# Nine instead of eight of every 26 tiles of a pair gathered by TensorE, and a later index load

**Trace summary.** How to read it: one execution, slowest core, us unless ns; L and a number is a source line. 1 busy time by engine, 2 the same in 40 slices (tenths; PEclk the granted TensorE clock), 3 DMA queues, 4 the chain that set the end, 5 groups by cost and what they waited for, 6 DMA issues and landing times.

```text
span 1601.9 us, 29189 instructions
## 1 busy us (share of the span) xinstructions
PE 1552.0 (97%) x10219; PEld 880.6 (55%) x10219; DVE 1009.0 (63%) x2296; ACT 143.9 (9%) x171; POOL 1223.4 (76%) x1138
## 2 busy tenths in 40 slices
PE   3999999999999999999999999999999999999994
PEld 2555555555555555555555555555555555555553
DVE  8766566666666566666666666666666666676451
ACT  5000000000000000000000000000000000011010
POOL 5777777777777777777777777777777777777774
PEclk9999999999999999999999999999999999999996
DMA  6222212222222222222222222212222222222220
GB/s 222 60 52 79 79 51 79 55 74 81 53 79 73 59 81 53 79 81 52 80 70 62 80 52 79 81 52 81 55 77 81 52 80 78 54 82 65 70 81 22
DMA packets 67082, 115.15 MB, mean 72 GB/s; under 512 B 29730, under 2 KB 32802, under 8 KB 66930
## 3 DMA queue, kind: packets, MB, share of 16 engines
q1 hardware_dynamic: 30050, 75.85, 14.4%
q0 software_dynamic: 36000, 36.94, 11.3%
q10 hardware_dynamic: 1008, 2.06, 0.4%
HBM read 111.41 MB, written 3.34 MB: 72 GB/s over the span
## 4 chain that ended last, share of the span: by engine, by line
PE 87%; POOL 7%; issue 2%; DVE 1%; ACT 1%; DMA 0%; POOLq 0%; DVEq 0%
PE ps_cand L950 75%; PE ps L380 11%; POOL gath L346 7%; ACT agg L602 1%; PE ps L418 0%; DMA src_k<-src_keys 0%; DVE row_sum L696 0%; DVE row_ssq L703 0%; ACT table_hi L596 0%; PE ps L403 0%; DVE xh L389 0%; DVE xh L712 0%; PE ps L927 0%; ACT xh L409 0%; DMA gath<-h_table,idx_pair 0%
## 5 line engine op out<-in xcount | busy, mean ns | idle before, releaser
L346 POOL DMA_INDIRECT gath<-h_table,idx_pair x1125 | 1213.2, 1078 | 349.1 <-issue 329.4
L950 PE MATMUL ps_cand<-table_hi,keyhot 128*128 128x448 f16 x3409 | 1203.8, 353 | 0.0
L950 PE MATMUL ps_cand<-table_lo,keyhot 128*128 128x448 f16 x3409 | 1202.4, 353 | 0.0
L773 DVE TENSOR_TENSOR picked<-ps_cand,cand_mask 128x448 f32<-128x448 f32 x487 | 299.0, 619 | 534.3 <-PE ps_cand L950 518.1
L950 PEld LDWEIGHTS ps_cand<-table_hi,keyhot 128*128 128x128 f16 x3409 | 333.8, 98 | 312.9 <-issue 5.4
L950 PEld LDWEIGHTS ps_cand<-table_lo,keyhot 128*128 128x128 f16 x3409 | 333.8, 98 | 300.3 <-issue 0.9
L780 DVE TENSOR_REDUCE gath<-picked 128x64 f32<-128x448 f32 x487 | 266.5, 609 | 0.0
L681 DVE TENSOR_SCALAR keyhot<-key_pair,key_iota 128x512 f16<-128x512 f16 (+2 forms) x868 | 246.8, 351 | 8.3 <-issue 8.1
L386 ACT ACTIVATE msg<-xh 128x832 f32<-128x832 f32 x124 | 111.4, 899 | 1428.5 <-DVE xh L799 1428.5
L380 PEld LDWEIGHTS ps<-onehot,msg 128*64 128x64 f32 x3224 | 199.8, 139 | 46.4 <-issue 46.4
L380 PE MATMUL ps<-onehot,msg 128*64 128x20 f32 (+1 forms) x3224 | 217.2, 217 | 0.0
(11 more groups left out here) (56 smaller groups left out, 77.4 us busy)
## 6 DMA issues: line engine op xcount, KB each, us to landing
edge_pair<-edges_t SPq DMA_DIRECT2D x62, 832.0 KB, 4.4
gath<-h_table,idx_pair POOLq DMA_INDIRECT x1125
key_pair<-key_table SPq DMA_DIRECT2D x62, 256.0 KB, 4.2
h_table<-xh SPq DMA_DIRECT2D x7, 224.0 KB, 2.0
x_b<-x_cols SPq DMA_DIRECT2D x1, 1568.0 KB
out<-x_sq SPq DMA_DIRECT2D x6, 224.0 KB, 5.5
idx_pair<-src_t SPq DMA_DIRECT2D x62, 13.0 KB, 1.7
xh<-x_rows ACTq DMA_DIRECT2D x4, 224.0 KB, 5.5
```

Source lines behind the costliest of these rows:

```text
L346: nc.gpsimd.indirect_dma_start(out=gath[u][:, r, :], out_offset=None, in_=h_table, in_offset=bass.IndirectOffsetOnAxis(ap=idx[u][:, r:r + ...
L773: nc.vector.tensor_tensor(picked[i][:, :, :], ps_cand[buf][:, 0:D * CAND].rearrange("p (d b) -> p d b", b=CAND), mask.to_broadcast([P, D, ...
L950: last = nc.tensor.matmul(bank[:, 0:D * CAND], keyhot[u % 2][:, a, i * P:(i + 1) * P], half[:, a, :, :].rearrange("p d b -> p (d b)"), sta ...
```

**Timings so far.**

- time, median of 3 runs: 1603.99 us
- time of the profiled execution: 1603.8 us
- span of the profile: 1601.9 us
- TensorE matmul (PE) busy: 1552.0 us, 97%
- VectorE (DVE) busy: 1009.0 us, 63%
- GpSimd (POOL) busy: 1223.4 us, 76%
- PE busy between 150 and 1400 us: 1250.00 of 1250.00 us, granted clock 1.00
- PE busy between 1550 and 1602 us: 30.30 of 52.00 us

**Reference program.**

```python
h = jnp.maximum(_layernorm(x, axis=-1), 0.0)
# _L0_gnn_ref(h, [src, dst], edge_attr, W1, b1, W2, b2):
msg = jax.nn.relu(h[src] + edge_attr)
agg = jax.ops.segment_sum(msg, dst, num_segments=6250)
y = jax.nn.relu((h + agg) @ W1 + b1) @ W2 + b2
out = x + y
```

**Modification.** TensorE makes 5 tiles in slots 0 and 2 and 4 tiles in slots 1 and 3, and GpSimd gathers 8 and 9. This holds for turns 1 to 27; in the first turn one slot goes from 4 to 5 tiles, and the last three turns keep their counts. `PE_MAX`, the width of the key tables, of the one-hots and of the masks, goes from 4 to 5. The indices of a pair are loaded when the sums of both chunks that had the buffer before are done, together with the edge features, and not when their gathers are done. Three tables of the prologue (`src_k`, `src_c`, `rel_0`) lie in buffers of the main loop.

```diff
-PE_TILES = (4, 4, 4, 4)
-PE_FIRST = (3, 4, 4, 4)
+PE_TILES = (5, 4, 5, 4)
+PE_FIRST = (3, 4, 5, 4)
 PE_LAST = ((4, 4, 4, 4), (3, 4, 3, 4), (3, 3, 2, 2))
 PE_MAX = max(PE_TILES)
...
-        rel_0 = sb("rel_0", [P, N_CHUNKS, TILES_PER_CHUNK], I32)
...
-        src_k = sb("src_k", [P, P * PE_MAX], I32)
...
-        src_c = sb("src_c", [P, N_CHUNKS, PE_MAX], I32)
...
+        src_k = msg[2].rearrange("p r d -> p (r d)")[:, 0:P * PE_MAX].bitcast(I32)
+        src_c = msg[1].rearrange("p r d -> p (r d)")[:, 0:N_CHUNKS * PE_MAX].bitcast(I32).rearrange(
+            "p (c r) -> p c r", r=PE_MAX)
+        rel_0 = keyhot[1][:, :, :].rearrange("p a e -> p (a e)")[:, 0:2 * N_CHUNKS * TILES_PER_CHUNK].bitcast(I32) \
+            .rearrange("p (c r) -> p c r", r=TILES_PER_CHUNK)
...
-                for u in range(h * PAIR, end):
-                    sp.wait_ge(gathered[u], 16 * pool_through(t - 1, u) if isinstance(t, int) else
-                               t * (16 * pool_tiles(1, u)) + 16 * (pool_tiles(0, u) - pool_tiles(1, u)))
+                sp.wait_ge(summed, t * SLOTS + (end - SLOTS))
                 sp.dma_start(idx_pair[h][:, :, :], src_t[:, rows, :]).then_inc(idx_loaded[h], 16)
-
-                sp.wait_ge(summed, t * SLOTS + (end - SLOTS))
                 sp.dma_start(edge_pair[h][:, :, :, :], edges_t[:, rows, :, :]).then_inc(edge_loaded[h], 16)
```

**Predicted.** The prediction took TensorE to set the pace of the main loop, with GpSimd just as full. It summed 1604 + 147 (55 tiles) - 8 (end) + 2 (prologue) = 1745 us, range 1733 to 1757 us.

**Outcome.** Change in run time: +8.2%.

The kernel takes 1736.03 us after the change, the median of 8 runs (1734.66 to 1737.41), and took 1603.86 us before it in the runs beside them. The ratio is 1.0823 with a 95% interval of 1.0811 to 1.0835. The profiled execution took 1734.69 us, its span is 1732.8 us, 130.9 us more than before. The granted clock of TensorE is 0.995 over the span (0.990 before).

The account below looks back on a forecast made before the run.

Parts of the forecast that it names:

- TensorE bounds the loop: Main loop: TensorE's chain of waits runs without a gap, 12.36 us a chunk, so TensorE sets the pace.
- each added tile costs its full 14 matmuls: Main loop: 55 more tiles on TensorE at 2.675 us each, 147 us, all of it on the path.
- the matmuls had almost nothing left to give: Main loop, TensorE: 2.675 us for one tile at a full granted clock, so the matmuls cannot get faster.
- the later index load: GpSimd, each pair: loading indices later takes away its lead but should cost nothing.
- about 4 us a pair of GpSimd's time stay free: Main loop: GpSimd's 17 gathers need 23.4 us a pair while TensorE takes 27.4 us.
- VectorE can carry a fifth mask and reduction: Main loop: VectorE waits on candidates for 420 of 1200 us, enough for the extra work.
- The gain at the end: Last three turns, counts unchanged: GpSimd enters them further ahead, counted as 8 us less.
- GpSimd's head start: Entry to the last three turns: with its spare time GpSimd comes some 9 us further ahead.
- two engines taken to be in balance: Main loop before the change: TensorE and GpSimd both full, GpSimd at 1201 us of a 1200 us window.
- The 2 us for wider tables in the prologue: Prologue: wider key tables may add 2 us.
- The rival with the greatest price: Main loop: GpSimd alone sets the pace, 34 gathers for 36 save 75 us, 1529 us; faster by over 0.2% got 0.01.

**Why the prediction was right.**

The main cause of the measured loss: TensorE sets the pace of the main loop without a gap, and the change gives it 55 tiles more to multiply. That costs 146.0 us up to turn 28 of 31. GpSimd, relieved, gives 15 us back in the last three turns, which leaves the 131 us by which the spans differ.

- That TensorE bounds the loop, and that each added tile costs its full 14 matmuls, was right. The forecast was 55 x 2.675 = 147 us; the trace shows 13.35 us in place of 10.70 us for a chunk with a fifth tile, 2.65 us, and 146.0 us in all. With half of the fifth tile's matmuls left out the kernel took 1663.8 us in place of 1736.0 us: half the columns, half the cost. A matmul took 10.70 us / 56 = 0.191 us at a granted clock of 1.00. The Trainium skill, in "TensorE: Matmul & The Clock Gate" under "Wait — 56ns, not 53.3ns?", gives the step of warm matmuls as the columns over 2.4 GHz and about 2.5 ns; for 448 columns that is an estimate of 0.189 us, and the trace agrees. By that estimate too the matmuls had almost nothing left to give.
- That the later index load, which waits for the sums of a pair and not for its gathers, would cost nothing was right. With everything of the change but the split the kernel took 1604.72 us against 1603.47 us, a ratio of 1.0009 (0.9999 to 1.0019). The reason given was that about 4 us a pair of GpSimd's time stay free. In that run it was not even needed, since GpSimd had as little idle time as before. In the changed kernel the load does hold GpSimd back, by a gap of about 5 us ahead of each pair, but there TensorE had no use for a greater lead: with about half of the gathers of the last three turns left out the changed kernel gained only 1.8 us.
- That VectorE can carry a fifth mask and reduction was right: it still waited on TensorE for 465 of 1200 us.
- The gain at the end was mis-sized: forecast 8 us, measured 15.1 us. The step that failed is GpSimd's head start, put at "some 9 us" without a working, from two engines taken to be in balance. GpSimd was the slower one at first: between 200 and 420 us it began 154 gathers, 1.43 us each, so the 9 of a chunk took 12.9 us against TensorE's 12.37 us. By turn 8 it was 9 gathers behind its count, and it stayed there. At the start of turn 28 it had 125 gathers not yet begun of which only 116 belonged to the last three turns, and after the change 111. That is 14 gathers, at about 1.34 us each (168.6 us for 126) some 19 us of head start, of which 15 reach the end; past that the end hangs on TensorE and on the last chunk's way through VectorE and ScalarE. With about half of the gathers of the last three turns left out, the kernel before lost 16.4 us and the changed kernel 1.8 us, and the difference of the two rose to 147.2 us.
- The 2 us for wider tables in the prologue were not there: TensorE's first candidate matmuls begin at 37.86 us in place of 37.73 us.
- The three errors, 1 us in the loop, 7 us at the end and 2 us in the prologue, all made the forecast too high, and together they are the 10 us between 1745 us and the 1734.7 us of the profiled execution.

The rival with the greatest price, that GpSimd alone had set the pace and 34 gathers a turn would give 1529 us, was wrong for the reason stated: TensorE had no gaps to take the tiles in.

**What to carry to other kernels.**

When two engines that share work are both full, moving work from one to the other costs its full price on the receiver, as it did here, and the relieved one's free time is worth nothing in the loop. Look for what comes back where the split changes: count the backlog of the relieved engine at the entry to that stretch (work items left against work items that belong to it), since in this kernel the backlog, not the idle time in the loop, told what the end gave back. An idle gap that stands ahead of every instruction of an engine belongs to the cost of that instruction: the page of the profile calls GpSimd 76% busy, and it was full. And a releaser in the rows is inferred: check it against what the program waits for.

**What the runs showed of the hardware.**

A gather of GpSimd took 0.94 us and 0.30 us ahead of it, 1.25 us from start to start, except at most of the times when VectorE's one-hot compare (fp16, seven instructions in a row) ran beside it. The timeline of the kernel before (start us, us, engine; idle before):

```profile
700.36 0.95 POOL L346 DMA_INDIRECT gath<-h_table,idx_pair  x1 [0.30 <-issue]
701.48 1.91 DVE L681 TENSOR_SCALAR keyhot<-key_pair,key_iota 128x512 f16<-128x512 f16 x7
701.62 2.60 POOL L346 DMA_INDIRECT gath<-h_table,idx_pair  x1 [0.30 <-issue]
...
714.50 0.95 POOL L346 DMA_INDIRECT gath<-h_table,idx_pair  x1 [0.31 <-issue]
714.82 2.24 DVE L681 TENSOR_SCALAR keyhot<-key_pair,key_iota 128x512 f16<-128x512 f16 x7 [0.38 <-issue]
```

The gather that met the compare at 701.48 us took 2.60 us; at 714.82 us it was the compare that took 2.24 us in place of 1.91. Between 200 and 420 us the kernel before had 17 such stretched gathers, 27.4 us beyond 0.94 us each, and the changed kernel 8, 11.5 us, because one of the two compares of a pair now falls into GpSimd's idle time. With it the mean of a gather between 200 and 1400 us fell from 1.08 to 1.03 us. (With the gap that is marked "issue" it fell from 1.38 to 1.29 us, but some of the 0.30 us gaps are now booked as waits on TensorE.) The Trainium skill, in "SBUF — State Buffer" under "Who interferes with whom", says that VectorE's two-port modes, which a tensor_scalar can enter, and GpSimd take a shared pair of ports whole, and whoever comes second blocks; both meetings above fit that. Others do not fit as it is worded, and in the changed kernel they are the rule:

```profile
715.57 2.35 POOL L348 DMA_INDIRECT gath<-h_table,idx_pair  x1 [0.30 <-issue]
...
715.88 1.92 DVE L679 TENSOR_SCALAR keyhot<-key_pair,key_iota 128x512 f16<-128x512 f16 x7
```

This gather began 0.31 us ahead of the compare and ended 0.12 us after it. Between 200 and 1400 us the changed kernel has 42 such meetings: each time the gather came first, by 0.20 to 0.80 us, was stretched, and ended 0.11 to 0.13 us after the compare. In the kernel before, of 96 compares 48 met a stretched gather that had come first and 27 one that had come second; with the other 21 the compare itself took longer. No run here set out to move or slow the compares, so the cause of the stretch is argued from the traces and not shown.

The granted clock was 1.00 (2.4 GHz) in the loop and 0.50 (1.2 GHz) in the last 16 us of all the ends looked at, whether TensorE had waited 18.6 us ahead of them or 3.6 us. TensorE was busy for 12.67 us of those 16 us before the change and after it, so the clock makes no difference between the kernels there.
